# Layer 1, first group of heads: where the next groups' keys and queries are turned and read out

## The chip, the cores and the metric

The kernel runs on the 8 cores of one Trainium2 chip. Each core does one of the 8 sequences (512 tokens, 128 features), and no core waits for another. The metric is the device time in microseconds (us) of the slowest core; lower is better. The five engines of a core are TensorE (PE; its weight loads are listed as PEld), VectorE (DVE), ScalarE (ACT), GpSimd (POOL) and SyncE (SP), and each works through its own stream of instructions in order.

## The reference, cut to what matters

Two layers, each an attention and a feed-forward part side by side on the same normalised input. Layer 0 is softmax attention with 16 heads of 64, and a gated feed-forward part. Layer 1 is what the change touches: a linear attention with 16 heads whose feature map is quadratic, and a mixture of 8 experts that each choose their tokens.

```python
# layer 1, attention (hidden_states: normalised tokens)
q = (hidden_states @ Wq.T).reshape(b, t, 16, 16).transpose(0, 2, 1, 3)
k = (hidden_states @ Wk.T).reshape(b, t, 16, 16).transpose(0, 2, 1, 3)
v = (hidden_states @ Wv.T).reshape(b, t, 16, 8).transpose(0, 2, 1, 3)
# _feature_map: xn = (x - mu) / sqrt(var + eps) * gamma + beta, then all products of pairs
phi_q, phi_k = _feature_map(q, gamma, beta), _feature_map(k, gamma, beta)
kv_cum = jnp.cumsum(phi_k[..., :, None] * v[..., None, :], axis=2)
num = jnp.einsum('bhtf,bhtfd->bhtd', phi_q, kv_cum)
den = jnp.einsum('bhtf,bhtf->bht', phi_q, jnp.cumsum(phi_k, axis=2))[..., None] + EPS
y = (num / den).transpose(0, 2, 1, 3).reshape(b, t, 128)
# layer 1, experts: each of the 8 takes its best 129 of the 512 tokens
scores = jax.nn.softmax(jnp.einsum('bsd,ed->bse', x, router_w), axis=-1)
gate_vals, sel_idx = jax.lax.top_k(jnp.swapaxes(scores, 1, 2), capacity)
```

The sum over the products of pairs is the square of a dot product, so the kernel computes the dot products of 16 features, squares them, masks them causally and multiplies them with the values.

## The kernel before

Everything is written out by hand: for each engine one function lists its instructions in order, and semaphores tie the engines together. Nothing is scheduled by a planner. The part that matters is the attention of layer 1, in the function `layer1`.

The 16 heads are taken in 4 groups (`GROUPS`) of 4 (`HPG`). The normalised projections lie in `PN`, with 8 slices u: u = 2g holds the keys of group g, u = 2g + 1 its queries. Before the dot products, each slice has to be turned and given gamma and beta:

- `turn_features(u)` on PE: four transposes of 128x128 into one PSUM bank (bank 5 for u of 2 and more). It waits, for u above 2, until slice u - 1 has been read out of that bank (`feats_out` at u). In the trace its rows are line L994.
- `features(u)` on ACT: one activation of 128x512 that reads the bank and writes `KF` or `QF`, and counts up `feats_out`. In the trace it is line L1245.

Each group then has four units of dot products, k = 4g to 4g + 3. `scores(k)` on PE (line L1011) writes banks 0 to 3 for an even k (4 heads) and banks 6 and 7 for an odd k (2 heads). It waits for `sq_done` at k - 1, the squares of the unit that was in these banks, and for k = 4g also for `feats_out` at 2g + 2. `square(k)` on ACT (line L1254) squares a unit into `A`. POOL masks the four diagonal blocks of a group (line L1550, `masked`), and `outputs(g, t)` on PE (line L1026) multiplies with the values, one group behind the scores.

The tables `FIRST_WINDOW` and `SECOND_WINDOW` say for each group which slices are turned behind its second unit (and its first two outputs) and which behind its fourth (and its last two outputs). ACT reads them out in the same places of its own list: after `square(4g + 1)` and after `square(4g + 3)`.

At the end of the first group PE has no outputs to compute. There stand six filler matmuls of 128x512 whose results nobody reads (`keep_busy` with `WARM_GROUP` = 6, line L77), behind a wait for `sct_copied`, since they write bank 4, out of which ACT first copies `SCT`.

Beside this, DVE finds the limit of each expert's choice: a long chain of max and replace steps on `LEFT` (line L1346 and following) that ends with `OVER` (line L1370, `taken`). PE turns `OVER` in `turn_marks` (line L1047) at the end of the third group, and DVE goes on with the marks. From there on come the gathering of the tokens, the last outputs, and the eight experts.

Of the kernel before, what the change touches and what calls it, by code (L numbers as in the profile page):

```python
# [73 lines left out]
def keep_busy(nc, PS, w, x, count, bank):  # L74

    for _ in range(count):
        nc.tensor.matmul(PS[:, bank, 0:x.shape[1]], w, x, start=True, stop=True)  # L77
# [6 lines left out]
def cols(t):  # L84
    return slice(t * P, (t + 1) * P)


def program(nc, x, smalls, w_qkv, w_o, w_rkv, w_qk1, w_vo1, w1, w2, out):
# [3 lines left out]
    with ExitStack() as whole:  # L92
        def sb(name, shape, dt=F32):
# [38 lines left out]
            IOTA1, SLOT1, CR, EPS, W1F, W2F, w_in, consts1, inverse_dram,  # L132
            x, smalls, w_qkv, w_o, w_rkv, w_qk1, w_vo1, w1, w2, norm2, added, stats2_ready, xh2_ready, xl2_ready)
        sync1, gpsimd1, tensor1, scalar1, vector1 = layer1(
            nc, whole, PS, ident, causal, CONST, X1, XS, XH2, XL2, RTH, RTL, WVO1, WV1H, WV1L, WQKH, WQKL, WARM,
            IOTA1, SLOT1, CR, EPS, W1F, W2F, w_in, consts1, gate_dram, place_dram, out, norm2, added,
# [711 lines left out]
def layer1(nc, whole, PS, ident, causal, CONST, X1, XS, XH2, XL2, RTH, RTL, WVO1, WV1H, WV1L, WQKH, WQKL, WARM,  # L848
# [3 lines left out]
    COLS = H1 * FEAT * 2  # L852
    PER_GROUP = 4
    FIRST_WINDOW = (2,), (5,), (7,), ()
    SECOND_WINDOW = (3, 4), (6,), (), ()
    UNITS1 = GROUPS * PER_GROUP
    WIDE = CAPACITY + CAPACITY % 2
    LOTS = (0, 3), (3, 6), (6, 8)
# [8 lines left out]
    with ExitStack() as st:  # L867
# [82 lines left out]
        def features_of(u):  # L950
            return (QF if u % 2 else KF)[:, u // 2, :]

        def unit(k):

            g, i = divmod(k, PER_GROUP)
            return (g, SPANS[2], slice(i - 1, i + 1), 6) if i % 2 else (g, SPANS[i // 2], slice(0, HPG), 0)

        def feature_bank(u):
            return 6 + u if u < 2 else 5
# [22 lines left out]
        def tensor(pe):  # L982
            def turn_features(u):

                if u == 0:
                    pe.wait_ge(cleared, 1)
                if u % 2 == 0:
                    pe.wait_ge(pj_normed, u // 2 + 1)
                if u == 2:
                    pe.wait_ge(v_copied, 1)  # L990
                elif u > 2:
                    pe.wait_ge(feats_out, u)
                for t in range(TILES):
                    last = nc.tensor.transpose(PS[:, feature_bank(u), cols(t)],  # L994
                                               PN[:, t, u, :, :].rearrange("p h f -> p (h f)"), ident[:])
                last.then_inc(feats_turned, 1)

            def scores(k):

                g, tiles, heads, bank = unit(k)  # L1000
                if k == 0:
                    pe.wait_ge(pj_normed, GROUPS)
                if k % PER_GROUP == 0:
                    pe.wait_ge(feats_out, 2 * g + 2)
                if k >= 2:
                    pe.wait_ge(sq_done, k - 1)
                a = 0
                for t in tiles:
                    for i, h in enumerate(range(HPG)[heads]):
                        rows = slice(SLOT * h, SLOT * (h + 1))  # L1010
                        last = nc.tensor.matmul(PS[:, bank + i, a:a + S - P * t], KF[rows, g, cols(t)], QF[rows, g, P * t:S],  # L1011
                                                start=True, stop=True)
                    a += S - P * t
                last.then_inc(sc1_ready, 1)

            def outputs(g, t):

                if t == 0:
                    if g == 0:
                        pe.wait_ge(v_copied, 1)  # L1020
                        pe.wait_ge(sct_copied, 1)
                    else:
                        pe.wait_ge(nd_copied, g)
                pe.wait_ge(masked, TILES * g + t + 1)
                for i in range(HPG):
                    last = nc.tensor.matmul(PS[SLOT * i:SLOT * (i + 1), 4, P * t:S], V1[:, t, HPG * g + i, :],  # L1026
                                            A[g % 2][:, i, at[t]:at[t + 1]], start=(t == 0),
                                            stop=(t == TILES - 1), skip_group_check=True)
                if t == TILES - 1:
                    last.then_inc(nd_ready, 1)  # L1030
# [11 lines left out]
            def turn_marks():  # L1042

                pe.wait_ge(taken, 1)
                pe.wait_ge(feats_out, 2 * GROUPS)
                for t in range(TILES):
                    last = nc.tensor.transpose(PS[:, 5, t * E:(t + 1) * E], OVER[:, cols(t)], ident[0:E, 0:E])  # L1047
                last.then_inc(marks_turned, 1)

            def count_marks():  # L1050

                pe.wait_ge(consts1, 1)
                pe.wait_ge(sel_ready, 1)
                marks = SELR[:].rearrange("p t k e -> p (t k e)")
                wide, end = 2 * E, 2 * E * TILES
                for t in range(TILES):
                    nc.tensor.matmul(PS[:, 5, end:end + E], CR[:, 1, :], SELR[:, t, 0, :], start=(t == 0),
                                     stop=False, skip_group_check=True)
                for k in range(1, TILES):
                    nc.tensor.matmul(PS[:, 5, k * wide:end], CR[:, 1, :], marks[:, 0:end - k * wide], start=False,  # L1060
                                     stop=False, skip_group_check=True)
                nc.tensor.matmul(PS[:, 5, 0:end], CR[:, 0, :], marks, start=False, stop=True,
                                 skip_group_check=True).then_inc(cum_ready, 1)
# [103 lines left out]
            for g in range(GROUPS):  # L1167
                k = PER_GROUP * g
                scores(k)
                if g == GROUPS - 1:  # L1170
                    count_marks()
                scores(k + 1)
                if g:
                    outputs(g - 1, 0)
                    outputs(g - 1, 1)
                for u in FIRST_WINDOW[g]:
                    turn_features(u)
                scores(k + 2)
                scores(k + 3)
                if g == 0:  # L1180
                    pe.wait_ge(sct_copied, 1)
                    keep_busy(nc, PS, WQKH[:, 0, :], WQKH[:].rearrange("p f n -> p (f n)"), WARM_GROUP, 4)
                if g:
                    outputs(g - 1, 2)
                    outputs(g - 1, 3)
                for u in SECOND_WINDOW[g]:
                    turn_features(u)
                if g == 2:
                    turn_marks()
# [51 lines left out]
        def scalar(act):  # L1241
            def features(u):

                act.wait_ge(feats_turned, u + 1)
                nc.scalar.activation(features_of(u), PS[:, feature_bank(u), :], ACT.Identity, scale=CONST[:, GB0:GB0 + 1],  # L1245
                                     bias=CONST[:, GB0 + 1:GB0 + 2]).then_inc(feats_out, 1)

            def square(k):
                g, tiles, heads, bank = unit(k)
                if g >= 2 and k % PER_GROUP == 0:  # L1250
                    act.wait_ge(nd_ready, g - 1)
                act.wait_ge(sc1_ready, k + 1)
                a, b = at[tiles[0]], at[tiles[-1] + 1]
                nc.scalar.activation(A[g % 2][:, heads, a:b], PS[:, bank:bank + heads.stop - heads.start, 0:b - a], ACT.Square,  # L1254
                                     scale=FEAT ** -0.5).then_inc(sq_done, 1)

            def copy_outputs(g):
                act.wait_ge(nd_ready, g + 1)
                if g >= 3:
                    act.wait_ge(nd_turned, g - 2)  # L1260
                nc.scalar.activation(ND[:, g % 3, :], PS[:, 4, :], ACT.Copy).then_inc(nd_copied, 1)
# [48 lines left out]
            for k in range(UNITS1):  # L1310
                g, i = divmod(k, PER_GROUP)
                square(k)
                if k == 0:
                    act.wait_ge(left_copied, 1)
                    nc.scalar.activation(SCT[:], PS[0:E, 4, :], ACT.Copy).then_inc(sct_copied, 1)
                if i == 1:
                    for u in FIRST_WINDOW[g]:
                        features(u)
                if i == PER_GROUP - 1:
                    if g:  # L1320
                        copy_outputs(g - 1)
                    for u in SECOND_WINDOW[g]:
                        features(u)
# [202 lines left out]
        def gpsimd(pool):  # L1526
# [25 lines left out]
            for e in range(TURNED_EXPERTS):  # L1552
                pool.wait_ge(pos_in[e % POS_RING], 16 * (e // POS_RING + 1))
                if e >= GO_RING:
                    pool.wait_ge(scattered, e - GO_RING + 1)
                nc.gpsimd.tensor_scalar(ONE[:, e % GO_RING, :], POS[:, e % POS_RING, :], SLOT1[:], 1.0, ALU.is_equal,  # L1556
                                        ALU.mult).then_inc(one_ready, 1)

        return sync, gpsimd, tensor, scalar, vector


# [42 lines left out]
```

## Time and profile before

Median of 3 runs: 200.75 us (198.92, 200.75 and 200.82). The profiled execution took 200.45 us; the span from the first to the last instruction of its slowest core, core 3, is 198.7 us.

| what | value |
|---|---|
| span of the slowest core / of all cores | 198.7 us / 197.0 to 198.7 us |
| time of the profiled execution | 200.45 us |
| PE busy | 187.8 us, 95% of the span |
| DVE busy | 144.0 us, 72% |
| ACT busy | 129.0 us, 65% |
| POOL busy | 70.0 us, 35% |
| chain that ended last, by engine | PE 80%, DVE 9%, ACT 5% |
| in that chain: L1011, L1026, L77, L994 | 6%, 5%, 6%, 2% of the span |

How to read it: a share of busy time is a mean over the whole span. The chain that ended last is followed back from the last instruction, at each step to what released it or to the instruction before it on its engine; time saved on it moves the end, as long as nothing else is later. In the rows further down "issue" is time in which an engine waited for nothing that the profile shows, "[0.96 <-ACT QF L1245]" means that the engine sat idle for 0.96 us and that this ended it, and one transpose or activation has one row or is merged into "x4" with its neighbours of the same line. An fp32 product has two passes, so that `scores` with 4 matmuls shows as x8.

### The profile page before, as it was taken

To read this page: it belongs to the slowest core of one execution; us is meant where nothing else is said; L and a number is where in the kernel's file an instruction comes from. 1 tells how busy PE (TensorE), PEld (TensorE's weight loads), DVE (VectorE), ACT (ScalarE), POOL (GpSimd) and SP (SyncE) were. 2 spreads that over 40 slices of the span, in tenths; PEclk is the share of its full clock that TensorE was granted. 3 is DMA by queue.
4 is the path that set the end of the run, shared out by engine and by line. 5 is a ranking of instruction groups with operands and counts; after the bars stand their busy time and mean duration, and the time that the engine had idled before them with its cause. 6 is when DMAs were issued, how large, how long until landed. Compare 5 with 4: busy or idle time off the path is not lost.

```text
span 198.7 us, 4339 instructions; the slowest of 8 cores (197.0 to 198.7 us)
## 1 busy us (share of the span) xinstructions
PE 187.8 (95%) x1651; PEld 126.8 (64%) x1651; DVE 144.0 (72%) x316; ACT 129.0 (65%) x285; POOL 70.0 (35%) x78
## 2 busy tenths in 40 slices
PE   6999988999999999999999899997899999899993
PEld 6976643574755637556485478865465585799982
DVE  2677785698888979888684839979996674665541
ACT  3458955677775777847767455769799682376530
POOL 6099970020000000002302006395656961697000
PEclk9999999999999999999999999889999999999999
DMA  8760002404022050310405500001640001542001
GB/s 119 273 207 3 0 0 59 105 2 138 24 61 101 1 162 1 95 68 18 145 1 92 176 0 5 0 2 45 218 166 0 3 0 44 176 134 79 3 0 53
DMA packets 8101, 13.81 MB, mean 69 GB/s; under 512 B 1536, under 2 KB 2304, under 8 KB 8080
## 3 DMA queue, kind: packets, MB, share of 16 engines
q1 hardware_dynamic: 8080, 13.53, 23.1%
q8 instruction: 13, 0.21, 0.4%
q14 instruction: 8, 0.07, 0.1%
HBM read 13.20 MB, written 0.32 MB: 68 GB/s over the span
## 4 chain that ended last, share of the span: by engine, by line
PE 80%; DVE 9%; ACT 5%; issue 3%; POOL 0%; DVEq 0%; POOLq 0%
PE PS L426 12%; PE PS L384 10%; PE PS L398 8%; PE PS L1011 6%; PE PS L77 6%; PE PS L1026 5%; PE PS L1107 4%; PE PS L1095 3%; DVE NMAX L701 3%; PE PS L446 3%; PE PS L994 2%; PE PS L1082 2%; PE PS L564 2%; PE PS L1124 2%; ACT PR L605 2%
## 5 line engine op out<-in xcount | busy, mean ns | idle before, releaser
L605 ACT ACTIVATE PR<-PS,NMAX 128x512 f32<-128x512 f32 x64 | 43.5, 687 | 23.9 <-DVE NMAX L701 23.8
L701 DVE TENSOR_REDUCE NMAX<-PS 128x2 f32<-128x1024 f32 x32 | 39.0, 1221 | 1.3
L712 DVE COPY PT<-PS 128x512 f32<-128x512 f32 x32 | 22.0, 687 | 11.6 <-PE PS L398 11.6
L384 PE MATMUL PS<-QK 64*128 64x512 f32 x192 | 30.1, 418 | 0.1
L398 PEld LDWEIGHTS PS<-ident,PR 64*128 64x128 f32 x512 | 18.5, 139 | 16.5 <-issue 15.0
L426 PE MATMUL PS<-PT,V 128*64 128x512 f32 x112 | 27.3, 605 | 1.8 <-issue 1.5
L1550 POOL TENSOR_TENSOR A<-A,causal 128x512 f32<-128x512 f32 x16 | 20.1, 1277 | 10.3 <-ACT A L1254 10.3
L398 PE MATMUL PS<-ident,PR 64*128 64x64 f32 x512 | 22.7, 228 | 0.2 <-ACT PT L613 0.2
L1254 ACT ACTIVATE A<-PS 128x768 f32<-128x768 f32 (+2 forms) x16 | 19.0, 1236 | 4.2 <-PE PS L1011 4.0
L613 ACT ACTIVATE PT<-PS 128x512 f32<-128x512 f32 x32 | 19.3, 602 | 2.7 <-PE PS L398 2.6
L342 POOL TENSOR_TENSOR KEY<-KEY 128x512 f32<-128x512 f32 x1 | 1.0, 1041 | 51.1 <-DVE KEY L799 51.1
L384 PEld LDWEIGHTS PS<-QK 64*128 64x128 f32 x192 | 16.1, 188 | 2.2 <-issue 0.9
L426 PEld LDWEIGHTS PS<-PT,V 128*64 128x64 f32 x112 | 6.8, 136 | 14.7 <-issue 14.1
L1011 PE MATMUL PS<-QF,KF 32*128 32x512 f32 (+3 forms) x128 | 14.0, 457 | 1.0 <-ACT A L1254 1.0
L1556 POOL TENSOR_SCALAR ONE<-POS,SLOT 128x512 fp32r<-128x512 f32 x6 | 12.3, 2059 | 7.3 <-DMA POS<-place_scratch 6.0
L1270 ACT ACTIVATE HG<-PS,CONST 128x129 f32<-128x129 f32 x32 | 9.2, 372 | 7.9 <-PE PS L1095 7.9
L71 DVE TENSOR_TENSOR QK<-PS,QK 128x512 fp32r<-128x512 f32 x16 | 10.9, 686 | 4.1 <-ACT QK L595 4.0
L605 ACT ACTIVATION_READ_ACCUMULATOR PR<-PS,NMAX 128x1 f32 x64 | 12.8, 201 | 0.0
L1011 PEld LDWEIGHTS PS<-QF,KF 32*128 32x128 f32 x128 | 8.5, 184 | 6.1 <-issue 2.5
L595 ACT ACTIVATE QK<-PS 128x512 fp32r<-128x512 f32 x16 | 9.6, 597 | 3.2 <-PE PS L67 2.8
L1026 PE MATMUL PS<-A,V 128*32 128x512 f32 (+3 forms) x128 | 10.5, 439 | 0.0
L77 PE MATMUL PS<-ident 128*128 128x128 f32 x38 | 7.6, 386 | 1.6 <-POOL ident L289 1.6
(273 smaller groups left out, 350.5 us busy)
## 6 DMA issues: line engine op xcount, KB each, us to landing
W1F<-w SPq DMA_DIRECT2D x8, 256.0 KB, 4.1
W2F<-w SPq DMA_DIRECT2D x8, 256.0 KB, 4.5
GT<-gate_scratch SPq DMA_DIRECT2D x8, 256.0 KB, 5.7
POS<-place_scratch SPq DMA_DIRECT2D x8, 256.0 KB, 3.9
RT<-inverse_scratch SPq DMA_DIRECT2D x14, 128.0 KB, 3.8
WRAW<-w_qkv SPq DMA_DIRECT2D x2, 384.0 KB, 7.8
WRAW<-w_qkv SPq DMA_DIRECT2D x1, 512.0 KB, 7.4
WO<-w_o SPq DMA_DIRECT2D x1, 512.0 KB, 9.2
```

The costliest lines, as they stand in the source:

```text
L77: nc.tensor.matmul(PS[:, bank, 0:x.shape[1]], w, x, start=True, stop=True)
L384: last = nc.tensor.matmul(PS[:, 2 * (c % 2) + s, :], QK[half, r, 0, qp, cols(i)], QK[half, r, 1, kp, :], start=(qp == 1), stop=(kp == 1))
L398: last = nc.tensor.transpose(PS[:, 4 + r, a:a + DH], PR[rows, c % 2, s, cols(t)], ident[rows, rows])
L426: last = nc.tensor.matmul(PS[HALVES[s], 6, :], V[:, t, h * DH:(h + 1) * DH], PT[n % 2][:, s, t, :], start=(t == 0), stop=(t == TILES - 1), ...
L605: last = nc.scalar.activation(PR[:, c % 2, s, :], PS[:, 2 * (c % 2) + s, :], ACT.Exp, bias=NMAX[:, c % 2, s:s + 1], accum_out=RSUM[:, c // ...
L613: nc.scalar.activation(turned_half(n, i, 1), PS[:, 5, :].rearrange("p (k q) -> p k q", q=DH), ACT.Copy).then_inc(tb_copied, 1)
L701: nc.vector.tensor_reduce(NMAX[:, c % 2, :], PS[:, b:b + 2, :], AX.X, ALU.max, negate=True).then_inc(max_ready, 1)
L712: nc.vector.tensor_copy(turned_half(n, i, 0), PS[:, 4, :].rearrange("p (k q) -> p k q", q=DH)).then_inc(ta_copied, 1)
L1011: last = nc.tensor.matmul(PS[:, bank + i, a:a + S - P * t], KF[rows, g, cols(t)], QF[rows, g, P * t:S], start=True, stop=True)
L1026: last = nc.tensor.matmul(PS[SLOT * i:SLOT * (i + 1), 4, P * t:S], V1[:, t, HPG * g + i, :], A[g % 2][:, i, at[t]:at[t + 1]], start=(t == ...
L1254: nc.scalar.activation(A[g % 2][:, heads, a:b], PS[:, bank:bank + heads.stop - heads.start, 0:b - a], ACT.Square, scale=FEAT ** -0.5).then ...
L1550: nc.gpsimd.tensor_tensor(diagonal, diagonal, causal[:].unsqueeze(1).broadcast_to([P, HPG, P]), ALU.mult).then_inc(masked, 1)
```

## The change

Slices 3 (the queries of the second group) and 4 (the keys of the third) leave the end of the first group. PE turns slice 3 ahead of the six fillers and slice 4 between the first and the second unit of the second group. ACT reads slice 3 out between `square(2)` and `square(3)`, and slice 4 between `square(4)` and `square(5)`. No instruction is added or taken away.

```diff
@@ -852,7 +852,7 @@
     FIRST_WINDOW = (2,), (5,), (7,), ()
-    SECOND_WINDOW = (3, 4), (6,), (), ()
+    SECOND_WINDOW = (), (6,), (), ()
     UNITS1 = GROUPS * PER_GROUP
@@ -1167,6 +1167,8 @@
             for g in range(GROUPS):
                 k = PER_GROUP * g
                 scores(k)
+                if g == 1:
+                    turn_features(4)
                 if g == GROUPS - 1:
                     count_marks()
                 scores(k + 1)
@@ -1178,6 +1180,7 @@
                 scores(k + 2)
                 scores(k + 3)
                 if g == 0:
+                    turn_features(3)
                     pe.wait_ge(sct_copied, 1)
                     keep_busy(nc, PS, WQKH[:, 0, :], WQKH[:].rearrange("p f n -> p (f n)"), WARM_GROUP, 4)
@@ -1310,6 +1313,10 @@
             for k in range(UNITS1):
                 g, i = divmod(k, PER_GROUP)
                 square(k)
+                if k == 2:
+                    features(3)
+                if k == 4:
+                    features(4)
```

On PE, from the fourth unit of the first group to the second unit of the second group (a unit of 4 heads is one row, one of 2 heads is two rows):

```order
 L1011 MATMUL PS<-QF,KF 128x256 x2
 L1011 MATMUL PS<-QF,KF 128x128 x2
+L994 MATMUL PS<-ident,PN 128x128 x4
 L77 MATMUL PS<-WQKH 128x512 x6
-L994 MATMUL PS<-ident,PN 128x128 x8
 L1011 MATMUL PS<-QF,KF 128x512 x4
+L994 MATMUL PS<-ident,PN 128x128 x4
 L1011 MATMUL PS<-QF,KF 128x256 x2
 L1011 MATMUL PS<-QF,KF 128x128 x2
```

The eight transposes of slices 3 and 4 stood together between the fillers and the next scores; now four of them stand ahead of the fillers and four behind `scores(4)`.

On ACT, from the read-out of slice 2 to that of slice 5, before (KF is an even slice, QF an odd one, and A a unit that is squared):

```order
 L1245 ACTIVATE KF<-PS,CONST 128x512
 L1254 ACTIVATE A<-PS 128x4x384
 L1254 ACTIVATE A<-PS 128x2x384
 L1245 ACTIVATE QF<-PS,CONST 128x512
 L1245 ACTIVATE KF<-PS,CONST 128x512
 L1254 ACTIVATE A<-PS 128x4x512
 L1254 ACTIVATE A<-PS 128x2x384
 L1245 ACTIVATE QF<-PS,CONST 128x512
```

The same piece of ACT's list in the changed kernel, where the lines stand 3 further down in the file:

```order
 L1248 ACTIVATE KF<-PS,CONST 128x512
 L1257 ACTIVATE A<-PS 128x4x384
 L1248 ACTIVATE QF<-PS,CONST 128x512
 L1257 ACTIVATE A<-PS 128x2x384
 L1257 ACTIVATE A<-PS 128x4x512
 L1248 ACTIVATE KF<-PS,CONST 128x512
 L1257 ACTIVATE A<-PS 128x2x384
 L1248 ACTIVATE QF<-PS,CONST 128x512
```

The read-out of slice 3 (QF) moved up by one square and that of slice 4 (KF) down by one: `square(3)` comes behind `features(3)`, and `features(4)` comes behind `square(4)`.

## Rows read from the trace of the kernel before

**Rows 1.** Chain that ended last, 136 to 144 us, core 3: start, length, what

```profile
136.02 0.92 PE PS L1011 x8
136.94 1.58 PE PS L77 x6
138.52 0.45 PE PS L994 x4
...
139.00 0.79 ACT QF L1245
139.79 0.14 issue
139.92 0.63 PE PS L994 x4
140.55 1.71 PE PS L1011 x16
142.26 1.64 PE PS L1026 x16
```

**Rows 2.** Busy time by stretch, core 3; columns: stretch, length, engines, PEclk, DMA share, GB/s

```profile
131.00:142.00 11.00, 9.04 (x72) 5.81 (x69) 9.88 (x33) 7.76 (x10) 8.19 (x8) 1.00 0.30 96
142.00:153.00 11.00, 11.00 (x119) 5.98 (x119) 9.70 (x48) 10.37 (x11) 6.29 (x5) 1.00 0.28 98
```

**Rows 3.** Timeline of ACT, core 3: start, length, line and operation, idle time before

```profile
132.93 1.88 ACT L1254 ACTIVATE A<-PS 128x2048 f32<-128x2048 f32 x1 [1.77 <-PE PS L1011]
134.71 0.57 ACT L1315 ACTIVATE SCT<-PS 8x512 f32<-8x512 f32 x1
...
135.87 0.76 ACT L1245 ACTIVATE KF<-PS,CONST 128x512 f32<-128x512 f32 x1
136.54 2.12 ACT L1254 ACTIVATE A<-PS 128x1536 f32<-128x1536 f32 x2
...
141.69 2.58 ACT L1254 ACTIVATE A<-PS 128x2048 f32<-128x2048 f32 x2 [0.32 <-PE PS L1011]
144.53 0.78 ACT L1245 ACTIVATE QF<-PS,CONST 128x512 f32<-128x512 f32 x1 [0.26 <-PE PS L994]
```

**Rows 4.** Three further pieces of the same chain, core 3: start, length, what

```profile
135.28 0.70 ACT A L1254
...
146.79 0.59 PE PS L994 x4
...
153.95 1.02 PE PS L1011 x8
```

**Rows 5.** Timeline of POOL, core 3, masking of tiles 1 to 3 of the first group

```profile
138.04 3.73 POOL L1550 TENSOR_TENSOR A<-A,causal 128x512 f32<-128x512 f32 x3 [1.88 <-ACT A L1254]
```

**Rows 6.** Timeline of DVE, core 3: end of the limit's chain, first marks

```profile
151.30 0.95 DVE L1370 TENSOR_SCALAR OVER<-SCT,LIMIT 8x512 f32<-8x512 f32 x1
153.99 0.19 DVE L1376 TENSOR_SCALAR SELR<-PS 128x32 fp32r<-128x32 f32 x1 [1.74 <-PE PS L1047]
```

**Rows 7.** Timeline of PE, core 3: the turning of the marks

```profile
153.54 0.41 PE L1047 MATMUL PS<-ident,OVER 8*128 8x8 f32 x4
```

**Rows 8.** Spans of the cores: us and mean granted TensorE clock

```profile
core 3: 198.7 us, clock 0.991
...
core 5: 198.1 us, clock 1.000
```

**Rows 9.** Timeline of PE, first scores of layer 1: core 0, then core 3

```profile
129.96 1.78 PE L1011 MATMUL PS<-QF,KF 32*128 32x512 f32 x16
...
131.72 1.78 PE L1011 MATMUL PS<-QF,KF 32*128 32x512 f32 x16
```

**Rows 10.** Busy time by stretch, columns of rows 2: one stretch of core 0, two of core 3

```profile
127.00:131.00 4.00, 3.90 (x28) 2.76 (x30) 3.79 (x14) 2.88 (x8) 2.10 (x3) 1.00 0.01 2
...
127.00:131.00 4.00, 3.78 (x16) 3.15 (x16) 3.04 (x11) 3.08 (x9) 1.83 (x3) 0.57 0.01 2
...
160.00:194.00 34.00, 32.93 (x271) 28.18 (x272) 18.74 (x50) 17.76 (x49) 16.11 (x9) 1.00 0.21 64
```

## The prediction

> **What bounds the kernel now.** I read the chain that ended last first, around the place of the change. From 136.02 us on it runs along PE, leaves PE once for ACT, and comes back [rows 1]: the fourth unit of scores, the six fillers (1.58 us), four transposes (slice 3, 0.45 us), then ACT's read-out of slice 3 (0.79 us) and 0.14 us of hand-over, then four transposes (slice 4, 0.63 us), both units of scores (1.71 us) and the first outputs (1.64 us). The read-out is on the path for one reason: slices 3 and 4 use the same PSUM bank, so PE may not turn slice 4 before ACT has emptied the bank, and PE's list has nothing between the two. From 138.97 to 139.92 us PE idles.
>
> The second view is the busy time by stretch [rows 2]. Between 131 and 142 us PE is busy 9.04 of 11 us, between 142 and 153 us all 11.00, with ACT at 10.37. So behind the place of the change PE has no gap in which saved time could be lost, but ACT comes close to being as full as PE. The third view is what PE shares with others there: ACT [rows 3], POOL [rows 5], and DVE's chain that must be done before PE turns the marks [rows 6, 7].
>
> **The change part by part.** Nothing is added; PE and ACT get the same instructions in another order. SP's and POOL's lists stay as they are. I walk both engines forward from 136.94 us, where the fourth unit of scores is issued; up to there nothing differs. Steps are start to start.
>
> Slice 3 on PE. It needs slice 2 read out: ACT's row starts at 135.87 and lasts 0.76 us [rows 3], so until 136.63, before PE gets there. Four transposes with other work ahead and behind take 0.59 us [rows 4]; of the two sets in the chain [rows 1], the one that PE idles behind takes 0.45, the one that it idles ahead of 0.63. Both will now stand in a full stream, so I take 0.59. PE turns slice 3 from 136.94 to 137.53.
>
> The fillers (1.58 us) then run from 137.53 to 139.11. They are now the cover for the read-out of slice 3. ACT's two squares at 136.54 take 2.12 us together, of which the second takes 0.70 [rows 3, 4], so the first ends at about 137.96. ACT starts `features(3)` then, takes 0.79 us (0.67 to the next start: 136.54 less 135.87), and is done at 138.75; with 0.14 us of hand-over PE could go on at 138.89. The fillers last until 139.11, so the read-out costs nothing, with 0.22 us to spare. Without fillers there would be a wait of 138.89 - 137.53 = 1.36 us.
>
> `scores(4)` needs the squares of unit 2, done at 137.96, and slice 3. It runs from 139.11 and takes 1.02 us, the price of a first unit of a group [rows 4], to 140.13. Then slice 4 is turned, 0.59 us, to 140.72; its bank has been empty since 138.75. `scores(5)` needs `square(3)`, which the change pushes behind `features(3)`: it ends by 139.45, over a microsecond before PE asks. The unit costs 1.71 less 1.02 = 0.69 us, so it is issued up to 141.41. Before, that point was 142.26 [rows 1]. **PE gains 0.85 us** at the first outputs. The idle row for the same gap says 0.95 (139.92 less 138.97); the 0.1 between them is that the four transposes ahead of a wait look cheaper than in a full stream. I take 0.85 and keep 0.95 as its upper bound.
>
> Then, who is late next. ACT squares unit 4 from 140.13 plus the 0.12 us that lie between scores and square (140.55 + 1.02 to 141.69), that is from 140.25. A first square takes 1.78 us to the next start (134.71 less 132.93), `features(4)` 0.67, `square(5)` 0.78 to its end: it is done at 143.48. Before, it was 141.69 + 2.58 = 144.27, so ACT gains 0.79 us. The outputs need the masks. POOL masks tile 0 ahead of the place of the change, and tile 1 from 138.04 by 139.3 (three blocks in 3.73 us) [rows 5], in time for 141.41; tiles 2 and 3 move back by up to 0.1 us, behind the later `square(3)`, to 141.9, and are asked for first behind the third and fourth units of that group, after 145.
>
> The narrowest place is slice 5. PE comes to it at 141.41 + 1.64 = 143.05, and it needs slice 4 read out: 140.25 + 1.78 + 0.78 = 142.81, with the hand-over 142.95. That is 0.1 us of slack, where in the kernel before slice 4 was read out ahead of the squares that start at 141.69 [rows 3], and PE came at 143.90: over 2 us. A miss costs its own size; if ACT's steps are all at their longer values (0.78 for 0.67, say), 0.1 to 0.2 us. After it PE's four transposes release `features(5)` at about 143.68, when ACT has just finished `square(5)`, so ACT keeps about 0.2 us of idle time there, as before (0.26) [rows 3], and the pattern of groups 2 and 3 goes on as it was, earlier by 0.85 us.
>
> DVE's chain does not move: `OVER` ends at 151.30 + 0.95 = 152.25 [rows 6], since the instruction that feeds it and `SCT` lie ahead of the change. PE asks for it at 153.54 [rows 7], from now on at 152.69. With 0.14 us of hand-over the slack shrinks from 1.15 us to 0.3. It holds, and DVE's 1.74 us of waiting for the marks is shortened. Behind the marks everything hangs on PE or on transfers that follow from it, with equal distances.
>
> The sum is 200.45 - 0.85 = 199.60 us for the profiled execution. The median of the runs shown is 0.30 above that execution, which gives 199.9 us. Bounds: a gain of 0.95 at most, and of 0.6 if slice 5 and the marks each lose a little, 199.8 to 200.15 by the median. For runs like the lowest one shown (198.92) the same gain gives 198.0 to 198.3.
>
> A rule that speaks against the change: the Trainium skill, Perfetto Trace Analysis, section Identifying the Most-Contended Engine, has one work on the engine with the highest occupancy first. In the stretch of the change that is DVE with 9.88 of 11 us, not PE with 9.04 [rows 2]; by the rule the sum would be 0 gained. The chain and the 1.15 us of slack at the marks put PE first here.
>
> **The rivals.** *The limit's chain becomes the bound.* If the chain on DVE ends over 0.3 us later than now [rows 6], PE waits in front of the marks, and the gain ends there; 1.15 us later and it is all gone, 200.7 us. For it speaks that DVE is busy 9.88 of 11 us; against it, that its chain needs nothing of what is moved. The same end, no gain, comes if ACT, at 10.37 of 11 us, can't follow. Together 0.10, at 200.3 to 200.75.
>
> *The clock falls (slower).* On core 3 the granted clock was 0.57 in 127 to 131 us, so for most of it at the lower of its two levels (1.2 instead of 2.4 GHz), though PE was busy 3.78 of 4 us; on core 0 it was 1.00 [rows 10]. Core 3 began the scores 1.76 us later [rows 9]. If moving the fillers behind the transposes let the clock fall likewise between 131 and 142 us, it would cost about 1.76 us against 0.85 gained: 200.75 + 0.9 = 201.65. It turns the result once the fall costs over 0.85, half of what core 3 lost. Against it: the change takes idle time away and keeps all fillers, and 131 to 142 us and 160 to 194 us are at 1.00 on core 3 and on the other seven cores alike [rows 2, 10]. 0.05.
>
> *The fall at 127 us does not come.* It lies ahead of the change and makes cores 2 and 3 the slowest. Without it core 5 (198.1) [rows 8] sets the time, 0.6 lower, and among the runs shown the lowest lies 1.83 below the median. The median after would then be 198.92 - 0.85 = 198.1. 0.22, as one of three runs looks like that.
>
> *The change does nothing* because the read-out was hidden anyway: ruled out by the chain [rows 1], where it is the released step of the chain.
>
> **How the numbers follow.** Gain of 0.6 to 0.95, like runs: 0.63, at 199.9 (own range 199.7 to 200.3). No such fall: 0.22, near 198.1. DVE or ACT binds: 0.10. Clock: 0.05. The range takes the first three, from 198.92 - 0.95 = 197.9 (rounded down) to 200.8. A measurement of this kernel can hardly tell 1% (2 us) from none; the gain is 0.4%. Faster by over 1% is only there if the two kernels are caught with different falls: half of 0.22, 0.11. Slower by over 1% needs the clock rival on top of more: 0.04. The rest, 0.85, is within 1%.
>
> **What would show it.** Right: PE has no idle time between the fillers and `scores(4)`; the two sets of transposes stand apart; `features(3)` lies under the fillers; the distance from the fourth unit of scores to the first outputs is 4.47 us and no longer 5.32; that from there to the marks is unchanged; DVE waits 0.9 us for the marks. Wrong: a wait of PE ahead of slice 5 for `features(4)` of over 0.2 us, a wait of PE ahead of the marks, or a granted clock under 1.00 between 131 and 142 us.

## The result, and the profile after

| | before | after |
|---|---|---|
| median of the runs | 200.44 us (22 runs) | 199.45 us (22 runs) |
| lowest run | 198.92 us | 198.03 us |
| ratio after / before | | 0.9932, 95% interval 0.9908 to 0.9956 |
| profiled execution, span of its slowest core | 200.45 us, 198.7 us | 198.34 us, 196.6 us |
| first scores of layer 1 to the marks | 21.82 us | 20.98 us |
| marks to the end of the span | 45.16 us | 45.16 us |

The change makes the kernel 0.7% faster by the ratio, against 0.4% forecast; 199.9 was predicted, 199.45 measured. In some executions one die or both run at a lower clock for the whole program; the ratios leave these out. The last two rows of the table are the clean comparison, since the span before holds another event, a fall of TensorE's clock at 127 us that hits single cores by chance, and the span after does not: 153.54 less 131.72 on core 3 before [rows 7, 9], 151.44 less 130.46 on core 2 after. They say 0.84 us, all of it gained by the marks, none given back behind them.

The chain that ended last, of the kernel after, from the fourth unit of scores to the first outputs (start, length, what; core 1), answering to [rows 1]:

```profile
134.82 0.92 PE PS L1011 x8
135.74 0.59 PE PS L994 x4
136.33 1.39 PE PS L77 x6
137.73 1.07 PE PS L1011 x8
138.80 0.59 PE PS L994 x4
139.38 0.85 PE PS L1011 x8
140.24 1.64 PE PS L1026 x16
```

ACT is gone from it. From the end of the fourth unit (135.74) to the first outputs (140.24) it takes 4.50 us; before, it was 142.26 less 136.94, 5.32 us. The timeline of PE on core 2 shows the same without the chain's merging, and the two ends of the comparison:

```profile
130.46 1.78 PE L1011 MATMUL PS<-QF,KF 32*128 32x512 f32 x16
...
133.60 0.93 PE L1011 MATMUL PS<-QF,KF 32*128 32x384 f32 x8 [0.77 <-ACT A L1257]
134.75 0.92 PE L1011 MATMUL PS<-QF,KF 32*128 32x256 f32 x8 [0.23 <-ACT A L1257]
135.60 0.66 PE L994 MATMUL PS<-ident,PN 128*128 128x128 f32 x4
136.02 1.63 PE L77 MATMUL PS<-WQKH 128*128 128x512 f32 x6
137.58 1.14 PE L1011 MATMUL PS<-QF,KF 32*128 32x512 f32 x8
138.65 0.66 PE L994 MATMUL PS<-ident,PN 128*128 128x128 f32 x4
139.24 0.92 PE L1011 MATMUL PS<-QF,KF 32*128 32x256 f32 x8
140.09 1.71 PE L1026 MATMUL PS<-A,V 128*32 128x512 f32 x16
...
151.44 0.41 PE L1047 MATMUL PS<-ident,OVER 8*128 8x8 f32 x4
```

No row from 135.60 on has an idle time in front of it. ACT on the same core, answering to [rows 3] (line numbers of the new file are 3 higher):

```profile
136.60 0.76 ACT L1248 ACTIVATE QF<-PS,CONST 128x512 f32<-128x512 f32 x1
137.27 0.78 ACT L1257 ACTIVATE A<-PS 128x768 f32<-128x768 f32 x1
138.79 1.88 ACT L1257 ACTIVATE A<-PS 128x2048 f32<-128x2048 f32 x1 [0.74 <-PE PS L1011]
140.56 0.77 ACT L1248 ACTIVATE KF<-PS,CONST 128x512 f32<-128x512 f32 x1
141.22 0.81 ACT L1257 ACTIVATE A<-PS 128x768 f32<-128x768 f32 x1
142.43 0.78 ACT L1248 ACTIVATE QF<-PS,CONST 128x512 f32<-128x512 f32 x1 [0.39 <-PE PS L994]
```

The read-out of slice 3 (136.60 to 137.36) lies under the fillers (136.02 to 137.58). That of slice 4 ends at 141.33, and PE comes to slice 5 at 141.73. The busy time by stretch on core 2, answering to [rows 2]:

```profile
131.00:142.00 11.00, 10.00 (x84) 5.72 (x77) 10.21 (x36) 9.60 (x10) 9.72 (x9) 1.00 0.39 94
142.00:153.00 11.00, 11.00 (x122) 6.28 (x120) 8.72 (x46) 10.02 (x13) 6.34 (x7) 1.00 0.27 99
```

PE is busy 10.00 of the 11 us instead of 9.04; what is idle are the two waits for squares ahead of the change, 0.77 and 0.23 us. DVE at the marks on core 2, answering to [rows 6], and POOL's row beside it:

```profile
150.43 0.48 DVE L1377 TENSOR_SCALAR OVER<-SCT,LIMIT 8x512 f32<-8x512 f32 x1
151.88 0.19 DVE L1383 TENSOR_SCALAR SELR<-PS 128x32 fp32r<-128x32 f32 x1 [0.97 <-PE PS L1047]
...
144.84 4.98 POOL L1557 TENSOR_TENSOR A<-A,causal 128x512 f32<-128x512 f32 x4 [2.81 <-ACT A L1257]
```

`OVER` is done at 150.91 and PE turns it at 151.44: 0.53 us, or 0.39 with 0.14 of hand-over.

### The profile page after: what moved, and what is told of

It reads as the page before. It is cut to its first block, busy times and chain, and to the rows that moved or that the text cites. A ratio compares the mean times of both kernels' runs of the same rounds, so it can differ in the third digit from the quotient of the medians.

```text
span 196.6 us, 4339 instructions; the slowest of 8 cores (195.8 to 196.6 us)
## 1 busy us (share of the span) xinstructions
PE 186.1 (95%) x1651; PEld 124.8 (63%) x1651; DVE 143.6 (73%) x316; ACT 128.4 (65%) x285; POOL 70.0 (36%) x78
## 4 chain that ended last, share of the span: by engine, by line
PE 76%; DVE 10%; ACT 5%; DMA 3%; issue 3%; SPq 0%; DVEq 0%
PE PS L426 12%; PE PS L384 10%; PE PS L398 9%; PE PS L1011 6%; PE PS L1026 5%; PE PS L1107 4%; DMA WRAW<-w_qkv 3%; PE PS L1095 3%; DVE NMAX L701 3%; PE PS L446 3%; PE PS L1082 2%; PE PS L994 2%; PE PS L564 2%; PE PS L1124 2%; ACT PR L605 2%
## 5 line engine op out<-in xcount | busy, mean ns | idle before, releaser
L77 PE MATMUL PS<-ident 128*128 128x128 f32 x38 | 7.0, 362 | 1.6 <-POOL ident L289 1.6
```

## The experiments

All are read in the same two ways. One is the distance on PE from the first scores of layer 1 to the turning of the marks, on cores whose clock stays up in between; within a run's cores it repeats to 0.03 us. The other is the mean span of the cores that kept their clock (mean granted clock of 0.9935 or more), over all executions, with its standard error. Fallen cores are those under 0.9935. Both leave out any die with a core under 0.90.

| kernel | scores to marks, us | span of kept cores, us | fallen cores | ratio to before (95%) |
|---|---|---|---|---|
| before | 21.82 | 196.99 ± 0.02 | 68 of 656 | |
| after, first set | 20.98 | 196.10 ± 0.03 | 9 of 156 | 0.9932 (0.9908 to 0.9956) |
| e1, after again | 20.98 | 196.17 ± 0.06 | 7 of 72 | 0.9950 (0.9895 to 1.0004) |
| e11, after again | 20.98 | 196.26 ± 0.06 | 8 of 84 | 0.9964 (0.9932 to 0.9995) |
| e2, slice 3 alone | 20.66 | 195.94 ± 0.05 | 8 of 80 | 0.9975 (0.9937 to 1.0012) |
| e10, slice 3 alone again | 20.66 | 195.80 ± 0.04 | 8 of 92 | 0.9937 (0.9907 to 0.9967) |
| e3, slice 4 alone | 21.96 | 197.27 ± 0.07 | 9 of 68 | 1.0038 (0.9993 to 1.0083) |
| e4, own bank | 21.17 | 196.33 ± 0.06 | 6 of 60 | 1.0004 (0.9957 to 1.0051) |
| e5, five fillers | 20.82 | 196.01 ± 0.06 | 3 of 80 | 0.9944 (0.9914 to 0.9975) |
| e6, no fillers | 20.86 | 196.02 ± 0.07 | 23 of 96 | 0.9968 (0.9937 to 0.9999) |
| e7, late read-out | 21.34 | 196.54 ± 0.04 | 3 of 80 | 0.9945 (0.9911 to 0.9978) |
| e8, slice 4 behind the pair | 20.77 | 195.93 ± 0.05 | 13 of 96 | 0.9951 (0.9921 to 0.9982) |
| e9, SCT copied late | 20.22 | 195.39 ± 0.04 | 8 of 80 | 0.9927 (0.9892 to 0.9961) |

The ratio is that of the slowest of 8 cores, and with one core in ten fallen by 1.9 us about every second execution holds one. So the ratio moves by which executions were drawn, while the first two columns do not. The fall need not come at 127 us: in the profile of e2 core 5 has its granted clock at 0.57 between 15 and 19 us instead.

### e1 and e11: the changed kernel again

Two theories stood at the start. A: one wait of TensorE is gone and nothing else. B: with less idle time the clock also falls more rarely, which would explain why 1.36 us were measured by the ratio (0.0068 of 200.4) where the trace shows 0.84.

> The changed kernel once more, for more executions of it beside the kernel before. Theory A (one wait of TensorE is gone and nothing else): every core is 0.84 us shorter, median and lowest alike, so a ratio of 0.9955 to 0.996; the share of cores whose clock falls is the same in both kernels. Theory B (the shorter idle time also makes falls of the clock rarer): the median moves by more than the lowest time, 1.0 to 1.4 us, ratio 0.993 to 0.995, and fewer cores than before show a granted clock under 0.99.

> The changed kernel a third time, on the same chip as the two above: 20.98 us from the first scores to the marks, cores that keep their clock at 196.1 us, 0.85 us under the kernel before. Theory B (falls of the clock rarer than before) would show as clearly fewer cores with a fall at 127 us than in the kernel before; theory A has one in ten to one in fifteen in both.

The kept cores are 0.83 us shorter over the three sets (147, 65 and 76 cores, mean 196.16, against 196.99), and the distance is 20.98 each time. Fallen cores: 24 of 312 in all, 7.7%, against 10.4% before; in the first set alone 5.8%, in the two repeats 9.6%. That difference is within chance, and the two repeats give ratios of 0.9950 and 0.9964, around the 0.9958 of the forecast. Theory A is enough; the surplus of the first set came with few fallen cores. A small effect of the change on the falls is not excluded.

### e2 and e10: slice 3 alone

```diff
-    SECOND_WINDOW = (3, 4), (6,), (), ()
+    SECOND_WINDOW = (4,), (6,), (), ()
...
                 if g == 0:
+                    turn_features(3)
                     pe.wait_ge(sct_copied, 1)
...
                 square(k)
+                if k == 2:
+                    features(3)
```

> Only slice 3 moves (turned ahead of the fillers, read out between the squares of units 2 and 3); slice 4 stays between the fillers and the next scores. Theory A: the fillers cover the read-out, so this half brings the whole 0.84 us: from the first scores of layer 1 to the marks 20.98 us, as in the changed kernel, against 21.82 before. Rival: both halves are needed, since slice 4 and its read-out still stand ahead of ScalarE's next square; then 0.3 to 0.5 us are gained at the marks.

> The kernel with slice 3 alone once more, to set it beside the changed kernel and the version before this one on one chip: 20.66 us from the first scores to the marks, cores that keep their clock at 195.9 us, 1.05 us under the kernel before, 0.2 us under the changed kernel.

PE on core 0 of e2:

```profile
129.92 1.78 PE L1011 MATMUL PS<-QF,KF 32*128 32x512 f32 x16
...
135.06 0.66 PE L994 MATMUL PS<-ident,PN 128*128 128x128 f32 x4
135.48 1.64 PE L77 MATMUL PS<-WQKH 128*128 128x512 f32 x6
136.97 0.63 PE L994 MATMUL PS<-ident,PN 128*128 128x128 f32 x4
137.52 1.78 PE L1011 MATMUL PS<-QF,KF 32*128 32x512 f32 x16
139.23 1.71 PE L1026 MATMUL PS<-A,V 128*32 128x512 f32 x16
...
150.58 0.41 PE L1047 MATMUL PS<-ident,OVER 8*128 8x8 f32 x4
```

Neither theory had this: half of the change gains more than the whole, 1.16 us against 0.84. The wait is gone here too. From the fillers' end, slice 4 and both units of scores take 139.23 less 136.97, 2.26 us; in the changed kernel the same twelve matmuls and transposes, with slice 4 between the units, take 140.09 less 137.58, 2.51 us; the fillers ahead of them take 1.49 us (136.97 less 135.48) instead of 1.56. The kept cores agree: 195.87 over both sets (156 cores), 0.3 under the changed kernel.

### e3: slice 4 alone

```diff
-    SECOND_WINDOW = (3, 4), (6,), (), ()
+    SECOND_WINDOW = (3,), (6,), (), ()
...
                 scores(k)
+                if g == 1:
+                    turn_features(4)
...
                 square(k)
+                if k == 4:
+                    features(4)
```

> Only slice 4 moves (turned between the first and second unit of the second group, read out behind the first square of it); slice 3 stays behind the fillers. Theory A: TensorE waits for the read-out of slice 3 all the same, now ahead of the scores, 0.95 us: no gain, 21.8 us from the first scores to the marks, ratio 0.999 to 1.001. Rival (each half brings a part): 0.3 to 0.5 us gained.

PE on core 4:

```profile
136.59 0.60 PE L994 MATMUL PS<-ident,PN 128*128 128x128 f32 x4
138.06 1.14 PE L1011 MATMUL PS<-QF,KF 32*128 32x512 f32 x8 [0.87 <-ACT QF L1247]
139.13 0.66 PE L994 MATMUL PS<-ident,PN 128*128 128x128 f32 x4
139.71 0.92 PE L1011 MATMUL PS<-QF,KF 32*128 32x256 f32 x8
```

The wait for the read-out of slice 3 only changed its place, as A had it, and the kernel is slower than before: 0.14 us at the marks, 0.28 by the kept cores. 0.87 us of waiting stay, and the transposes between the two units cost on top of it.

### e4: slice 4 in a bank of its own, order of before

```diff
-            return 6 + u if u < 2 else 5
+            return 6 + u if u < 2 else 4 if u == 4 else 5
...
+                elif u == 4:
+                    pe.wait_ge(feats_out, 3)
```

(and the first outputs, which write bank 4, wait for `feats_out` at 5)

> The order of the kernel before, but slice 4 is turned into PSUM bank 4 in place of bank 5, so that it no longer waits until slice 3 is read out. If the shared bank were the only reason for the wait (as the prediction put it), 0.85 us or more are gained. Theory A with the second need counted, that the next scores multiply with slice 3 itself: slice 4's 0.59 us cover part of the read-out, 0.35 us of waiting stay ahead of the scores, 0.56 to 0.63 us are gained, 21.2 to 21.26 us from the first scores to the marks.

PE on core 1:

```profile
136.01 1.04 PE L996 MATMUL PS<-ident,PN 128*128 128x128 f32 x8
137.48 1.78 PE L1013 MATMUL PS<-QF,KF 32*128 32x512 f32 x16 [0.43 <-ACT QF L1248]
```

0.65 us gained by distance and 0.66 by the kept cores (the interval of its ratio, 0.9957 to 1.0051, is too wide to tell). The shared bank was not the only reason: the scores need slice 3 itself, and 0.43 us of the wait stay.

### e5 and e6: fewer fillers

The changed kernel with `WARM_GROUP` = 5, and with 0.

> The changed kernel with 5 fillers in place of 6 at the end of the first group (a filler computes nothing that is read). The prediction's walk left the read-out of slice 3 0.22 us to spare under the six fillers: then TensorE gains 0.2 us. The trace of the changed kernel has ScalarE done with slice 3 at 137.36 us and TensorE at the next scores at 137.58 (core 2); less 0.14 us of hand-over that leaves 0.08: then 0.05 to 0.1 us are gained, 20.9 us from the first scores to the marks against 20.98, and a wait of 0.1 to 0.2 us shows ahead of the scores.

> The changed kernel without these fillers. TensorE then idles about 1.5 us between slice 3 and the next scores, and the scores start where they start with five fillers. Theory A (only the waits count): 20.9 us from the first scores to the marks, cores that keep their clock at 196.0 to 196.1 us, and as many cores with a fall of the clock as before (about one in ten, all at 127 us). Theory B (idle time here calls falls of the clock): granted clock under 1.00 between 131 and 145 us on some cores, and more cores at 197.5 us and above than in the changed kernel.

e5 gains 0.16 us at the marks, with no idle time shown ahead of the scores, so the cover under six fillers was 0.12 to 0.16 us: the scores start 6.96 us behind the first scores in e5, 7.00 in e6, 7.12 in the changed kernel. In e6 something else happens. PE on core 2, and then on core 0 of the same execution:

```profile
137.01 1.14 PE L1011 MATMUL PS<-QF,KF 32*128 32x512 f32 x8 [1.20 <-ACT QF L1248]
138.08 0.66 PE L994 MATMUL PS<-ident,PN 128*128 128x128 f32 x4
```

```profile
137.07 2.09 PE L1011 MATMUL PS<-QF,KF 32*128 32x512 f32 x8 [1.20 <-ACT QF L1248]
139.09 1.11 PE L994 MATMUL PS<-ident,PN 128*128 128x128 f32 x4
```

And the busy time by stretch of core 0, where the third number from the right is the granted clock:

```profile
136.00:138.00 2.00, 0.93 (x4) 0.54 (x8) 1.86 (x7) 1.67 (x3) 1.52 (x2) 0.74 0.63 182
138.00:140.00 2.00, 2.00 (x12) 0.71 (x4) 1.86 (x7) 0.78 (x1) 2.00 (x2) 0.50 0.91 345
140.00:142.00 2.00, 2.00 (x21) 1.09 (x24) 1.83 (x8) 2.00 (x3) 1.06 (x2) 0.91 0.29 101
```

On core 0 the clock went to the lower of its two levels behind the idle time, and the distance to the marks became 152.43 less 130.08 = 22.35 us, 1.5 more than on core 2. Three of the eight cores of this execution (0, 5 and 7) show it, and over all executions 23 of 96 cores are fallen against 68 of 656 before. The mean clock sorts them: 14 of the 23 have the 0.991 that cores 0, 5 and 7 have here, which no core of the changed kernel has, and 9 have 0.983 to 0.986, like core 1 here, which fell at 127 us, and like the 24 fallen cores of the changed kernel (all 0.985 or 0.986). So the 14 look like what the missing fillers add. Here theory B's mechanism is real: in this order of the work the fillers compute nothing, and they keep the clock up.

### e7: slice 4 read out later

```diff
-                if k == 4:
+                if k == 5:
                     features(4)
```

> The changed kernel, with slice 4 read out behind both squares of the second group's first half, not between them. The prediction gave the turning of slice 5 only 0.1 us of slack: a read-out that is 0.70 us later should make TensorE wait 0.4 to 0.6 us ahead of slice 5, and leave 0.25 to 0.45 us of the gain: 21.4 to 21.6 us from the first scores to the marks. If the slack were large (0.7 us or more), nothing would change: 20.98.

PE on core 3, the row of slice 5:

```profile
141.70 0.66 PE L994 MATMUL PS<-ident,PN 128*128 128x128 f32 x4 [0.29 <-ACT KF L1248]
```

The read-out comes 0.70 us later and 0.36 us are lost at the marks, so the slack in the changed kernel was 0.34 us and not 0.1, and less is lost than the run was expected to lose. The trace of after says nearly the same: read out at 141.33, asked for at 141.73, which is 0.40 us, or 0.26 less the hand-over.

### e8: slice 4 behind the pair

```diff
                 scores(k)
-                if g == 1:
-                    turn_features(4)
...
                 scores(k + 1)
+                if g == 1:
+                    turn_features(4)
```

> The changed kernel, but slice 4 is turned behind the second unit of the second group, not between its two units; ScalarE's list stays. Slice 3 alone reached the marks in 20.66 us where the changed kernel takes 20.98. If the 0.32 us are the price of standing between two units of scores (32-row matmuls on one side, 128-row transposes on the other, each change of kind paid twice), they come back here: 20.66 us, cores at 195.8 to 195.9 us. If they come from where ScalarE reads slice 4, nothing changes against the changed kernel: 20.98.

PE on core 2:

```profile
137.43 1.78 PE L1011 MATMUL PS<-QF,KF 32*128 32x512 f32 x16
139.14 0.66 PE L994 MATMUL PS<-ident,PN 128*128 128x128 f32 x4
139.73 1.71 PE L1026 MATMUL PS<-A,V 128*32 128x512 f32 x16
```

20.77 us: 0.21 of the 0.32 us come back with ACT's list unchanged, so standing between the two units costs 0.21 us. The other 0.11 lie between this place and the one right behind the fillers: the fillers take 1.56 us ahead of scores (135.87 to 137.43 here) and 1.49 ahead of transposes (e2), and slice 4 takes 0.59 us here against 0.55 in e2.

Why the place costs is not shown. One account is the change of the matmuls' shape. As the rows print it (128*128, 32*128, 128*32), the changed kernel changes shape four times from the fillers to the first outputs, e8 three times and e2 twice; but the first of these steps is worth 0.21 us and the second 0.11, so there is no one price for a change. The other account is that the two units overlap when nothing stands between them. A pair of units without a change of shape speaks for it: units 2 and 3 take 1.56 us in e9, where nothing parts them (134.25 to 135.81), and 2.00 us in the changed kernel (133.60 to 135.60), where a wait of 0.23 us does. That is 0.21 us beyond the wait itself, as much as the four transposes cost here.

### e9: a version that beats both

e2 with the fillers and their wait taken out, and

```diff
                 square(k)
-                if k == 0:
+                if k == 3:
                     act.wait_ge(left_copied, 1)
                     nc.scalar.activation(SCT[:], PS[0:E, 4, :], ACT.Copy).then_inc(sct_copied, 1)
```

> A version that may beat both: slice 3 ahead as in the run with slice 3 alone, slice 4 right ahead of the scores, the six fillers and their wait taken out, and ScalarE's copy of SCT moved from behind the first square to behind the fourth (the fillers wrote the bank that it reads, so it had to come first). The 0.23 us that TensorE waits for the second square go, and the read-out of slice 3 sets the next scores, 0.45 us earlier than with slice 3 alone. DVE's chain of the limit leaves TensorE 0.40 us of slack ahead of the marks in that run, so 0.40 us are gained at the marks: 20.26 us from the first scores to the marks, cores at 195.5 to 195.6 us. If the idle time of over 1 us calls a fall of the clock, granted clock under 1.00 shows between 131 and 145 us and the cores are at 197 us or above.

PE on core 3:

```profile
134.25 1.62 PE L1011 MATMUL PS<-QF,KF 32*128 32x384 f32 x16 [0.77 <-ACT A L1253]
135.81 0.65 PE L994 MATMUL PS<-ident,PN 128*128 128x128 f32 x4
137.73 0.63 PE L994 MATMUL PS<-ident,PN 128*128 128x128 f32 x4 [1.27 <-ACT QF L1244]
```

The wait of 0.23 us for the second square is gone, with 0.21 us more for the parted pair, and the distance is 20.22 us, 1.60 under before and 0.76 under the changed kernel; the kept cores say 1.60 and 0.77. 8 of 80 cores are fallen, no more than before, and the granted clock is 1.00 between 131 and 145 us on all eight cores of the profiled execution, though PE idles 1.27 us here. Why the idle time calls the clock down in e6 and not here is open; the two kernels differ in where the idle time lies and in one wait less ahead of it.

## Why the prediction was right, and where its steps were off

**The main step held.** PE's wait between slices 3 and 4 ended, the read-out of slice 3 moved under the fillers, and 0.84 us were gained at the marks and at the end, with 0.85 forecast. e2 and e3 show that this comes from slice 3's move alone.

**Two terms of the sum were mis-sized and cancelled by luck.** Slice 3 and the fillers were put at 0.59 + 1.58 = 2.17 us; they took 1.99 (137.73 less 135.74): four transposes ahead of fillers take 0.42 us (135.60 to 136.02 on core 2), and not the 0.59 of those between other work. `scores(4)`, slice 4 and `scores(5)` were put at 1.02 + 0.59 + 0.69 = 2.30; they took 2.51. The 0.69 is the price of a second unit that stands right behind the first; torn apart, it took 0.85. Either error alone would have put the gain 0.2 us off. The Trainium skill, TensorEngine Tiling (Array Packing), section Key Properties, says that changing the tiling mode, not just the tile, drains the TensorE. The runs show that parting the pair costs 0.21 us (e8), but not that the mode is why: a mere wait between two units of one tiling cost the same 0.21 (e9 against the changed kernel).

**The step that failed: slice 4's move costs nothing.** The prediction walked past it at the price of its transposes. It should have asked what each half brings: with slice 3 read out under the fillers, slice 4 may follow them at once, and moving it loses 0.32 us (e2 against the changed kernel). The change leaves a quarter of what it could have brought.

**"For one reason"** was wrong: the shared bank accounted for 0.65 us; a wait of 0.43 remains with a bank of its own, as the next scores need slice 3 itself (e4).

**The slacks.** Under the fillers 0.22 us were forecast, 0.12 to 0.16 measured (e5, e6). At slice 5 it was 0.1 against 0.34 (e7): from the start of `scores(4)` PE takes 4.15 us to get there (141.73 less 137.58) and not 3.94, by the price of the split, while the read-out of slice 4 ends 3.75 us behind it, with 3.70 in the sum. At the marks it was 0.3 against 0.39: that DVE's chain does not move was right only on balance. `OVER` took 0.47 us less, the step ahead of it more, and the chain ended 20.45 us behind the first scores instead of 20.53.

**The rivals.** DVE's chain did not bind, though DVE stayed the busiest engine of the stretch at 10.21 of 11 us; the rule of the Trainium skill, Perfetto Trace Analysis, section Identifying the Most-Contended Engine, would have had 0 gained, and the run gave 0.84. The fall of the clock did not come in the changed kernel between 131 and 142 us, on any of the eight profiled cores; e6 shows that it does come when the fillers are taken out there, and that it costs 1.5 us, near the 1.76 that were put on it. The measured 199.45 lies outside the 199.7 to 200.3 that went with the likeliest case. Of the 0.45 us between it and 199.9, 0.31 are that the kernel before has a median of 200.44 over 22 runs and not the 200.75 of three. For the rest stands the third case, a fall at 127 us that comes or doesn't: 10 of the 17 executions that gave the ratio are under 199 us, where the forecast had one in three free of it. The faster case by over 1% did not come about.

## What to carry to other kernels

When a wait is on PE's path because a read-out is late, look for work that PE does anyway and move it under the read-out, and try each half of such a move alone: one half may bring all of it, the other only costs. Keep the units of scores together; four transposes between two of them cost 0.21 us more than behind them. Filler matmuls can be counted down only while the granted clock is watched on all eight cores: five instead of six gained 0.16 us, none at all gained 0.12 on most cores and lost 1.4 us on the others (22.35 against 20.98).

## What the hardware showed that I had not expected

The last step of DVE's chain, `OVER` of 8x512, took 0.95 us in the kernel before [rows 6] and 0.48 after, and the step of 8x128 ahead of it took 1.17 us in the changed kernel and 0.40 in e9, with nothing changed in either. The rows of POOL suggest why. Timelines of POOL, whose four masks end at 151.97, and DVE before (core 3):

```profile
146.94 5.03 POOL L1550 TENSOR_TENSOR A<-A,causal 128x512 f32<-128x512 f32 x4 [2.03 <-ACT A L1254]
...
150.99 0.28 DVE L1368 TENSOR_REDUCE LIMIT<-BOTH 8x1 f32<-8x130 f32 x1
```

Timeline of DVE, after (core 2), with POOL's masks ending at 149.82 in the row shown above:

```profile
148.80 1.17 DVE L1372 TENSOR_TENSOR BOTH<-TOPS,TURNED 8x128 f32<-8x128 f32 x1
```

Timelines of DVE and POOL, e9 (core 3), with masks ending at 149.72:

```profile
149.46 0.40 DVE L1366 TENSOR_TENSOR BOTH<-TOPS,TURNED 8x128 f32<-8x128 f32 x1
...
144.75 4.97 POOL L1551 TENSOR_TENSOR A<-A,causal 128x512 f32<-128x512 f32 x4 [2.02 <-ACT A L1253]
```

Each time `OVER` or the step of 8x128 started while a mask ran, it ended shortly behind the mask: 152.25 behind 151.97, 149.97 behind 149.82, 149.86 behind 149.72. So these two look as if they wait for the mask to end. Not every DVE instruction does: the reduction at 150.99 ran beside the fourth mask (from about 150.7, an estimate from 5.03 us for four) and took 0.28 us, as it does in the changed kernel with no mask beside it. The Trainium skill, SBUF — State Buffer, section Who interferes with whom, has DVE and GpSimd share one pair of ports under an exclusive lock, held for a whole instruction. The rows fit that; no run here changed POOL's work alone, so it is argued, not shown. It matters because moving PE's work moves POOL's masks, and these seem to set the length of single steps of DVE's chain, by about 0.5 us for one instruction, as much as the slack ahead of the marks.
